# The attention mask as an add on VectorE instead of a matmul, and the normalisation on ScalarE

## What was changed

The mask is kept in float32, an add on VectorE puts it on the scores in PSUM, the two mask matmuls per head and the bf16 identity go, and the product with the reciprocal is done by ScalarE.

```diff
-    def score_ops(e, qi, head, sbk):
-        return [
-            e.matmul(ph(sbk)[:, 0:384], lhsT=idb, rhs=mkb[qi % 2][:, 0:384],
-                     start=True, stop=False),
+    def sm_scores(qi, kv, j):
+        head = 4 * kv + j
+        sbk = j
+        em("tensor", lambda e, qi=qi, head=head, sbk=sbk: [
             e.matmul(ph(sbk)[:, 0:384],
                      lhsT=qall[:, head, 128 * qi:128 * qi + 128],
                      rhs=kfm[:, head // 4, 128 * qi:128 * qi + 384],
-                     start=False, stop=True),
-            e.matmul(ph(sbk)[:, 384:SC_N], lhsT=idb,
-                     rhs=mkb[qi % 2][:, 384:SC_N], start=True, stop=False),
+                     start=True, stop=True),
             e.matmul(ph(sbk)[:, 384:SC_N],
                      lhsT=qall[:, head, 128 * qi:128 * qi + 128],
                      rhs=kfm[:, head // 4, 2304:2308],
-                     start=False, stop=True)]
+                     start=True, stop=True)],
+           reads=[r_qall, r_kfm], writes=[r_pb[sbk]], n=2)
...
     def sm_stats(qi, kv, j):
...
+        em("vector", lambda e, qi=qi, sbk=sbk: e.tensor_add(
+            ph(sbk)[:, 0:SC_N], ph(sbk)[:, 0:SC_N], mkb[qi % 2]),
+           reads=[r_mk[qi % 2]], writes=[r_pb[sbk]])
         em("vector", lambda e, sbk=sbk, j=j: e.reduce_max(
             st_neg[j], ph(sbk)[:, 0:SC_N], AX.X, negate=True),
...
     def sm_norm(qi, kv, j):
...
-        em("vector", lambda e, j=j: e.tensor_scalar_mul(
-            prb[j][:, 0:SC_N], exb[j][:, 0:SC_N], st_rec[j]),
+        em("scalar", lambda e, j=j: e.activation(
+            prb[j][:, 0:SC_N], exb[j][:, 0:SC_N], AF.Identity,
+            scale=st_rec[j]),
            reads=[r_ex[j], r_bst[j]], writes=[r_pr[j]])
```

More of the change, by code:

```diff
@@ L68, in _make_mask @@
             m[qi, :, 384 + j] = np.where(j <= qcol, 0.0, NEG)
-    return m.astype(ml_dtypes.bfloat16)
+    return m
 def _prep_lhsT(w, oc):
@@ L161, in build_nc @@
     dxs = nc.dram_tensor("xs", [SINK, D], F32, kind="ExternalInput").ap()
-    dmask = nc.dram_tensor("mask", [NQI, 128, SC_N], BF16, kind="ExternalInput").ap()
+    dmask = nc.dram_tensor("mask", [NQI, 128, SC_N], F32, kind="ExternalInput").ap()
     dwqt = nc.dram_tensor("wqt", [16, 128, DC, 128], F32, kind="ExternalInput").ap()
@@ L226, in build_nc @@
            for i in range(2)]
-    mkb = [sb(f"mk_{i}", 66560 + 800 * i, [128, SC_N], BF16)
+    mkb = [sb(f"mk_{i}", 66560 + 1568 * i, [128, SC_N], F32)
            for i in range(2)]
-    idb = sb("idb", 68160, [128, 128], BF16)
     h_b = sb("h_b", 140800, [128, 8, SPAN], BF16)
@@ L463, in build_nc @@
        writes=[r_wot[0]], alias=[r_wqb[0], r_wqb[1], r_ajk], sem="wo0")
-    em("scalar", lambda e: e.copy(idb, idf), reads=[r_misc],
-       writes=[r_misc], alias=[r_xnT[tt] for tt in range(NBT)])
     st_neg = [stats[:, 8 + i:9 + i] for i in range(4)]
@@ L540, in transpose_head @@
             sbk = j
[L541 to L544, removed]
+            em("tensor", lambda e, sqi=sqi, head=head, sbk=sbk: tr_ops(e) + [
+                e.matmul(ph(sbk)[:, 0:384],
+                         lhsT=qall[:, head, 128 * sqi:128 * sqi + 128],
+                         rhs=kfm[:, head // 4, 128 * sqi:128 * sqi + 384],
+                         start=True, stop=True),
+                e.matmul(ph(sbk)[:, 384:SC_N],
+                         lhsT=qall[:, head, 128 * sqi:128 * sqi + 128],
+                         rhs=kfm[:, head // 4, 2304:2308],
+                         start=True, stop=True)],
+               reads=[r_pr[pslot], r_misc, r_qall, r_kfm],
+               writes=[r_pb[tb], r_pb[sbk]], n=6)
         em("scalar", lambda e, j=j, tb=tb, psl=psl: [
```

## What the kernel has to compute

```python
scores = jnp.einsum('bhtd,bhsd->bhts', q, k_full) / np.sqrt(HEAD_DIM)
mask = _sink_window_mask(t)[None, None, :, :]      # (k <= q) & ((k < 4) | (k >= q - 255))
# _masked_softmax:
ms = jnp.where(mask, scores, floor)
row_max = jnp.max(ms, axis=-1, keepdims=True)
ex = jnp.exp(ms - row_max) * mask
attn = ex / jnp.maximum(jnp.sum(ex, axis=-1, keepdims=True), 1e-09)
...
out = jnp.einsum('bhts,bhsd->bhtd', attn, v_full)
...
x = x + out @ wo.T                                  # 4 x 4096 x 2048
g = (layernorm(x) @ gate_w.T) * gate_s
u = (layernorm(x) @ up_w.T) * up_s
x = x + ((silu(g) * u) @ down_w.T) * down_s
```

## Baseline

| | |
|---|---|
| median of 2 runs | 3285.39 us (3278.2 and 3292.58) |
| profiled execution | 3291.31 us, slowest core's span 3289.7 us |
| spans of the 8 cores | 3261.3 to 3289.7 us |
| PE busy | 2870.1 us (87% of the span) |
| ScalarE (ACT) busy | 886.6 us (27%) |
| VectorE (DVE) busy | 798.4 us (24%) |
| attention stage | about 461 to 882 us of the span |

### Profiler output for the unedited kernel

The page is one execution under the profiler, slowest core; times in us unless marked ns, Lnnn a source line. Parts: engine busy times, 40 slices in busy tenths (PEclk is TensorE's granted clock), DMA queues, the critical chain, the costliest instruction groups (busy, mean ns, idle before and its releaser), DMA issues.

```text
span 3289.7 us, 43005 instructions; the slowest of 8 cores (3261.3 to 3289.7 us)
## 1 busy us (share of the span) xinstructions
PE 2870.1 (87%) x13984; PEld 1381.1 (42%) x13984; DVE 798.4 (24%) x1742; ACT 886.6 (27%) x1745; POOL 83.1 (3%) x158
## 2 busy tenths in 40 slices
PE   4999987777689879999999878777999999987777
PEld 2454444545334444444444333334444444433333
DVE  4531247777522221111111011112111111101111
ACT  2420038778521032222221211213222222110000
POOL 0000000000000000000000000000000000000000
PEclk9999999999999979999999988887999999998889
DMA  6312220000342324444443454323444444344442
GB/s 160 110 27 39 39 43 5 6 5 5 59 123 93 87 77 115 116 115 116 115 116 86 113 134 115 102 72 95 116 115 114 114 114 114 77 128 123 120 105 68
DMA packets 69052, 296.02 MB, mean 90 GB/s; under 512 B 7780, under 2 KB 14052, under 8 KB 49380
## 3 DMA queue, kind: packets, MB, share of 16 engines
q1 hardware_dynamic: 44360, 203.08, 18.3%
q0 software_dynamic: 24480, 90.19, 16.2%
HBM read 362.44 MB, written 20.97 MB: 117 GB/s over the span
## 4 chain that ended last, share of the span: by engine, by line
PE 79%; issue 6%; DMA 6%; DVE 6%; ACT 3%; DVEq 0%; ACTq 0%; SPq 0%; POOLq 0%
PE pb L765 19%; PE pb L771 18%; PE pb L874 17%; PE pb L446 7%; PE pb L702 6%; DMA out<-osb 3%; PE pb L527 2%; PE pb L405 2%; PE pb L673 2%; PE pb L866 1%; DVE stats L515 1%; ACT xnst L663 1%; DVE stats L513 1%; DMA wot<-wot 1%; PE pb L387 1%
## 5 line engine op out<-in xcount | busy, mean ns | idle before, releaser
L765 PE MATMUL pb<-xn2T,gub 128*128 128x512 bf16 x2816 | 639.4, 380 | 0.0
L771 PE MATMUL pb<-xn2T,gub 128*128 128x512 bf16 x2816 | 636.5, 379 | 0.0
L874 PE MATMUL pb<-dnb,h_a 128*128 128x512 bf16 x2048 | 456.8, 381 | 31.7 <-PE pb L874 17.4
L765 PEld LDWEIGHTS pb<-xn2T,gub 128*128 128x128 bf16 x2816 | 276.2, 98 | 334.4 <-issue 4.3
L771 PEld LDWEIGHTS pb<-xn2T,gub 128*128 128x128 bf16 x2816 | 275.5, 98 | 332.3
L776 ACT ACTIVATE silub<-pb,gs_sb 128x512 f32<-128x512 f32 x176 | 120.9, 687 | 929.5 <-PE pb L765 929.5
L790 DVE SCALAR_TENSOR_TENSOR h_a<-pb,us_sb,silub 128x512 bf16<-128x512 f32 x144 | 108.2, 751 | 889.5 <-PE pb L771 889.5
L874 PEld LDWEIGHTS pb<-dnb,h_a 128*128 128x128 bf16 x2048 | 196.8, 98 | 291.7 <-issue 67.5
L829 ACT CAST dnb<-dnf 128x2048 bf16<-128x2048 f32 x44 | 83.5, 1898 | 646.0 <-PE pb L874 482.1
L702 PE MATMUL pb<-wot,aoall 128*128 128x512 bf16 x1024 | 227.1, 385 | 22.0 <-DMA wot<-wot 22.0
L446 PE MATMUL pb<-xnT,wqb 128*128 128x512 bf16 x1024 | 221.2, 379 | 0.0
(11 more groups left out here) (83 smaller groups left out, 1977.1 us busy)
## 6 DMA issues: line engine op xcount, KB each, us to landing
gf<-gt SPq DMA_DIRECT2D x88, 1024.0 KB, 5.2
gub<-ut POOLq DMA_DIRECT2D x88, 512.0 KB, 7.4
dnf<-dnt SPq DMA_DIRECT2D x44, 1024.0 KB, 5.2
dnb<-dnt POOLq DMA_DIRECT2D x44, 512.0 KB, 5.7
xb<-xo SPq DMA_DIRECT2D x16, 1024.0 KB, 4.9
xb<-xo SPq DMA_DIRECT2D x32, 512.0 KB, 4.8
out<-osb SPq DMA_DIRECT2D x64, 256.0 KB, 2.8
wqb<-wqt POOLq DMA_DIRECT2D x16, 512.0 KB, 5.2
```

Of the source, the lines that this page charges most:

```text
L765: e.matmul(ph(gb), lhsT=gub[gsl][:, dc, :], rhs=xn2T[:, dc, 512 * grp:512 * grp + 512], start=(dc == 0), stop=(dc == DC - 1))
L771: e.matmul(ph(ub), lhsT=gub[usl][:, dc, :], rhs=xn2T[:, dc, 512 * grp:512 * grp + 512], start=(dc == 0), stop=(dc == DC - 1))
L874: e.matmul(ph(tt), lhsT=h_ap(4 * i4 + k, tt), rhs=dnb[dsl][:, k, :], start=False, stop=(4 * i4 + k == IC - 1))
```

## Forecast, written ahead of the run

The prediction took ScalarE to bound the attention stage: 1.45 us more in each of 64 groups, 93 us, plus some 10 us for lower clock, giving 3388 us, between 3345 and 3435 us.

## Measured

New time over old: 1.0453, so slower.

The changed kernel is slower: the ratio to the kernel before is 1.0453, with a 95% interval of 1.0414 to 1.0491. Its typical runs take 3434 to 3464 us, where the kernel before takes 3291 us beside it, so about 149 us more.

What follows compares the result with a forecast made beforehand.

Steps and rivals of the forecast that it cites:

- The stage becomes bound by ScalarE: Attention stage: 2.25 us of products on ScalarE's 5.2 us, plus 0.4 us waiting, make a group 7.9 us instead of 6.46.
- Stretches at the lower clock may add some 10 us: Attention stage: TensorE idles more, and its stretches at the lower clock may add some 10 us.
- The two changes on VectorE nearly cancel: Attention stage, VectorE: loses the normalisation, 0.423 us, and gains an add, estimated at 0.56 us for 388 columns.
- The removed matmuls: Attention stage, TensorE: two mask matmuls per head go; the large one advances TensorE by 0.16 us.
- The strongest way to the other side: Overlapping ScalarE instructions and shorter TensorE waits: loop grows only 0.8 us, 51 us in all, kernel 3336 us; within 2%, chance 0.10.

## Looking back

### Why the prediction was right about the direction and some 50 us short

**The main cause.** The product of the probabilities with the reciprocal went to ScalarE, which already did the exponentials and the copies. In its queue, which it works off in order, the four products of 0.6 us stand behind four exponentials (2.25 us) and ahead of the copies and of the next exponentials, so a group of four heads grew from 6.5 to 7.94 us even with TensorE at its full 2.4 GHz: 92 us over 63 group lengths. TensorE waits during that time, its clock falls to 1.2 GHz for most of the stage, and the transposes and scores, now at 1.28 us per head, delay the copies: 56 us more. Together the stage took 559.87 us instead of 411.98. Two runs show the split. With twelve extra matmuls per group whose results nothing reads, the changed kernel's stage took 503.90 us at clock 0.99 instead of 559.87 us at 0.65, and the kernel 3377.53 us instead of about 3437. With the product alone on ScalarE and the mask still a matmul, the kernel took 3515.32 us, which is worse than the whole change; with the same extra matmuls its stage fell from 645.32 to 520.01 us.

**"The stage becomes bound by ScalarE", 7.9 us per group: right at full clock, and in its figure partly by luck.** The prediction put 2.25 us of products onto ScalarE's 5.2 us of work per group and 0.4 us for two transposes that wait for a bank, and came to 7.9 us. With TensorE kept active the group took 7.94 us. But ScalarE's work in it was 7.15 us (450.19 us over 63) and not 7.5, and its idle time 0.8 us and not 0.4, of which 0.51 us was the wait for TensorE before the third copy. The two errors cancel.

**"Stretches at the lower clock may add some 10 us": the step that failed.** It was worth 56 us in the stage, and about 61 us in the kernel's time (1.0453 less 1.0268, times 3291 us). The profile before has a granted clock of 0.99 in this stage, and the prediction expected it to stay there but for short stretches, without a row or a sum for their 10 us. In the old group TensorE was idle for 0.40 us ahead of a group's first transposes and for 0.25 us ahead of the third head's; in the changed one, at full clock, for 1.74 and 1.10 us, with two matmuls fewer per head in between, and the clock came down to 0.65 on average. With this term at its measured size, 93 + 56 us over 3291 us give 3440 us, which is what the ratio gives; the range ended at 3435. The time before that the prediction started from, 3285.39 us from two runs, was 6 us low as well.

**"The two changes on VectorE nearly cancel": right, for the two together.** The halves of the change do not add up: at full clock the product alone on ScalarE lengthens the stage by 108 us (520.01 less 411.98), the add alone on VectorE by 96 us (507.64 less 411.98), and both together by 92 us. With the add alone (product left on VectorE) VectorE worked without a break and the group took 8.07 us, with or without the extra matmuls; that kernel took 3382.76 us. In the changed kernel VectorE worked 355.89 of 559.87 us and set nothing. In it the add is not a second cause of the loss beside the product: at full clock the group is 8.22 us with the product on ScalarE and the mask as a matmul, and 7.94 us with the mask as an add.

**The removed matmuls, 0.16 us per head by the prediction, had no term in its sum.** With the mask simply left out of the kernel before, the group took 6.07 us at full clock instead of 6.46, and the kernel 3269.79 us, ratio 0.9935. At the low clock they count nearly double, 0.34 us per head (1.62 us with them, 1.28 us without) against 0.19 us at full clock (0.84 and 0.65 us, with the extra matmuls). Four heads of 0.34 us would make 1.36 us, and the groups of these two kernels, 10.24 and 8.89 us, differ by 1.35 us. This is why the product on ScalarE alone lost 224 us, and the whole change only 149.

**The strongest way to the other side did not come.** It supposed that ScalarE's instructions overlap at their ends and that the removed matmuls shorten each wait for TensorE, so that a group grows by only 0.8 us. They do overlap (four products take 2.13 us, not 4 times 0.602), and it saved 0.12 us per group against the 2.25 us that were priced, not the 0.65 us that 3336 us would have needed.

**What the Trainium skill says of it.** Its page "TensorE: Matmul & The Clock Gate", section "A second HAM failure mode: psum-queue depth-cycling", describes a kernel in which TensorE "micro-idles between MM groups frequently enough that HAM oscillates", HAM being the monitor that gates the clock. This case's trace agrees: behind the first group TensorE was never idle for more than 1.74 us at a stretch, and the clock went from group to group through 0.50, 0.60, 0.78 and 0.63. The same page of the Trainium skill, section "Part 1: The HAM clock gate", gives this gate only a half and a full rate. Here the step from head to head is 1.28 us in the group at clock 0.50 and 0.65 us with TensorE kept active (643.00 to 643.65), a ratio of nearly two, so the means in between are mixtures of both.

What stays open: which of the idle stretches lowers the clock. The one before the product with V is as long in the kernel before (1.01 us) as in the changed one (1.00 us), so it does not do so by itself; between the two that grew, before the first and before the third head's transposes, no run decides, as all twelve extra matmuls were put in or left out together. Nor was an order of ScalarE's queue tried in which the first product follows the second exponential.

### What to carry to other kernels

The granted clock near 1 that this stage had before belonged to the balance of its loop, and did not outlast a change of that balance. If a change makes another engine the limit of a loop that TensorE serves in short bursts, price the loop twice, at full clock and at half, and look for the point at which TensorE's half-clock burst comes back onto the path. Before work is moved to an engine because its busy share is low, add the queue of that engine for one turn of the loop: ScalarE had a busy share of 27% of the span, but 5.2 of the 6.5 us of this loop.

### What the runs showed that was not expected

- Half of the change loses less than all of it: with the mask as an add on VectorE and the product left there too, the kernel took 3382.76 us instead of about 3437.
- Twelve additional matmuls per group, whose results nothing reads, took 1.8% off the kernel's time (ratio 1.0453 to 1.0268). In the kernel in which VectorE set the group they changed nothing (ratio 1.0282 and 1.0283).
- TensorE's busy share does not tell its clock. With the product alone on ScalarE it was busy 470 of 645 us (73%) at a clock of 0.66, and in the kernel before 304 of 412 us (74%) at 1.00. At the low clock the same matmuls stay busy longer, so a slow engine looks just as busy.
- Where VectorE set the group, a clock of 0.71 or of 0.99 made no difference (508.29 and 507.64 us of the stage).
